# Layer 0 attention of a two-layer sequence model: one chunk of the values product in each step, turned outputs in the rotation of three PSUM banks

**Profiler page.** How to read it: one execution, slowest core, us unless ns; L and a number is a source line. 1 busy time by engine, 2 the same in 40 slices (tenths; PEclk the granted TensorE clock), 3 DMA queues, 4 the chain that set the end, 5 groups by cost and what they waited for, 6 DMA issues and landing times.

```text
span 1563.0 us, 21384 instructions
## 1 busy us (share of the span) xinstructions
PE 1285.6 (82%) x6356; PEld 769.4 (49%) x6360; DVE 865.3 (55%) x1853; ACT 761.8 (49%) x1546; POOL 329.0 (21%) x332
## 2 busy tenths in 40 slices
PE   5188868897887888889999799989999799616996
PEld 3054545453554544435565454644565354405785
DVE  4086348626741864567737676476647676384430
ACT  2086438436842862357625675356635566102231
POOL 2142224123311420131103211141103211001322
PEclk9599989998998998899999999999999899857999
DMA  6800350071008002070002700072001800401643
GB/s 213 95 1 1 70 52 1 1 105 18 1 25 97 1 5 105 1 146 17 0 1 46 143 0 0 0 137 52 0 0 30 159 0 0 145 31 41 176 142 74
DMA packets 70384, 83.30 MB, mean 53 GB/s; under 512 B 4450, under 2 KB 65714, under 8 KB 69940
## 3 DMA queue, kind: packets, MB, share of 16 engines
q1 hardware_dynamic: 66804, 76.18, 24.0%
q0 software_dynamic: 3520, 6.37, 1.9%
HBM read 44.71 MB, written 12.65 MB: 37 GB/s over the span
## 4 chain that ended last, share of the span: by engine, by line
PE 67%; DVE 8%; issue 7%; ACT 7%; DMA 5%; SPq 4%; POOL 1%; ACTq 0%; DVEq 0%; POOLq 0%
PE PS L431 8%; PE PS L415 7%; PE PS L585 6%; PE PS L907 6%; PE PS L599 4%; PE PS L763 4%; PE PS L851 4%; PE PS L1255 4%; PE PS L857 4%; PE PS L1237 3%; PE PS L403 3%; SPq L1009 3%; PE PS L405 3%; DMA kl_stack<-ring 3%; ACT ring L665 3%
## 5 line engine op out<-in xcount | busy, mean ns | idle before, releaser
L665 ACT ACTIVATE ring<-ring,negmax 128x512 f32<-128x512 f32 x256 | 176.1, 715 | 129.6 <-DVE negmax L713 127.5
L713 DVE CUSTOM_DVE_ANT_0 ring<-PS,kl_stack 128x512 f32<-128x512 f32 x256 | 165.0, 684 | 77.0 <-PE PS L574 77.0
L484 ACT ACTIVATE ring<-PS,negmax 128x512 f32<-128x512 f32 x256 | 174.2, 685 | 67.2 <-DVE negmax L511 56.4
L511 DVE TENSOR_REDUCE negmax<-PS 128x1 f32<-128x512 f32 x256 | 164.7, 682 | 40.1 <-PE PS L405 39.8
L753 POOL TENSOR_SCALAR kl_stack<-vals,tscale 128x2048 f32<-128x2048 f32 x64 | 126.3, 1975 | 267.0 <-DVE negmax L713 267.0
L585 PE MATMUL PS<-ident,ring 128*128 128x128 f32 x1024 | 144.9, 293 | 19.2 <-ACT ring L665 17.8
L585 PEld LDWEIGHTS PS<-ident,ring 128*128 128x128 f32 x1024 | 122.9, 151 | 58.4 <-ACT ring L665 29.8
L415 PEld LDWEIGHTS PS<-ident,ring 128*128 128x128 f32 x1024 | 116.7, 143 | 64.9 <-issue 41.2
L574 PE MATMUL PS<-k_stack,q_stack 97*128 97x512 bf16 x256 | 79.9, 415 | 75.1 <-DMA k_stack<-pen_rows 36.9
L415 PE MATMUL PS<-ident,ring 128*128 128x128 f32 x1024 | 139.8, 280 | 0.5
L403 PE MATMUL PS<-k_stack,q_stack 128*128 (+1 forms) x256 | 104.0, 406 | 29.2 <-DMA kl_stack<-ring 17.9
(11 more groups left out here) (172 smaller groups left out, 2269.2 us busy)
## 6 DMA issues: line engine op xcount, KB each, us to landing
q_stack<-ring SPq DMA_DIRECT2D x16, 512.0 KB, 8.2
k_stack<-ring SPq DMA_DIRECT2D x32, 256.0 KB, 7.5
kl_stack<-ring SPq DMA_DIRECT2D x32, 256.0 KB, 8.2
qk_parts<-ring SPq DMA_DIRECT2D x12, 512.0 KB, 2.9
q_stack<-qk_parts SPq DMA_DIRECT2D x24, 256.0 KB, 14.1
k_stack<-qk_parts SPq DMA_DIRECT2D x24, 256.0 KB, 15.8
q_stack<-in_L_cond_fc1s SPq DMA_DIRECT2D x4, 1024.0 KB, 5.1
q_stack<-in_L_cond_fc2s SPq DMA_DIRECT2D x4, 1024.0 KB, 8.2
```

What stands on the lines that cost most here:

```text
L484: nc.scalar.activation(p, PS[:, q, :], ACT.Exp, bias=negmax[:, s.slot % 2, q:q + 1], scale=1.0, accum_out=rsum[:, s.slot, q:q + 1]).then_i ...
L511: nc.vector.tensor_reduce(negmax[:, par, q:q + 1], PS[:, q, :], AX.X, ALU.max, negate=True).then_inc(a.mx, 1)
L665: nc.scalar.activation(p, p, ACT.Exp, bias=negmax[:, n % 2, q:q + 1], scale=-1.0).then_inc(a.ex, 1)
L713: nc.vector.tensor_tensor_reduce(probs[par][:, q * L:(q + 1) * L], PS[:, q, :], bias_ring[:, par * RB + q * L:par * RB + (q + 1) * L], -1. ...
```

**Starting point.**

| | before |
|---|---|
| median of 3 runs | 1563.08 us (1562.02 to 1564.61) |
| the profiled execution | 1565.01 us, span of its records 1563.0 us |
| PE busy | 1285.6 us, 82% |
| DVE busy | 865.3 us, 55% |
| ACT busy | 761.8 us, 49% |
| chain that ended last, by engine | PE 67%, DVE 8%, issue 7%, ACT 7%, DMA 5% |

**Task.**

```python
def _L0_cond_ref(x, torus_dist, time_emb, mask, ...):
    ...
    scores = jnp.einsum('bhqd,bhkd->bhqk', q, k) / np.sqrt(hd).astype(np.float32)
    scores = scores - torus_dist[:, None, :, :] * torus_scale[None, :, None, None]
    scores = jnp.where(pad, NEG_INF, scores)
    attn = jax.nn.softmax(scores, axis=-1)
    attn = jnp.nan_to_num(attn, nan=0.0)
    out = jnp.einsum('bhqk,bhkd->bhqd', attn, v)
    out = jnp.transpose(out, (0, 2, 1, 3)).reshape(B, L, D)
    x = x + out @ Wout
    h2 = layer_norm(x, ln2_g, ln2_b)
    x = x + (jax.nn.gelu(h2 @ W1 + b1) @ W2 + b2)
    return x
```

**Change tried.** Each step from a group's last head on has one chunk of the product with the values, between the first two and the last two turnings of the step: chunk 0 one step behind the group's last head, chunk 3 four steps behind. Turned outputs and turned normalised outputs take their turn in the rotation of the three banks instead of bank 6, in the order in which TensorE makes them (`turned0`), and the counters of free banks stand for them too. `copy_raw` follows the exponentials of the step with chunk 3, `turn_out` comes one step later ahead of the turnings, and `turn_normed` another step later between turnings 0 and 1. VectorE normalises ahead of its copy of chunk 1, ScalarE always copies chunks 0 and 2 and VectorE 1 and 3. A slot of turned probabilities is free chunk by chunk, since `pv` now counts chunks. The loops run over H + 7 steps, the last ones with no scores.

```diff
@@ -277,9 +277,7 @@
                 self.raw = sem(name + "_pv_sbuf")
                 self.ot = sem(name + "_outT")
                 self.rec = sem(name + "_rsum")
-                self.on = sem(name + "_normed")
                 self.ct = sem(name + "_normedT")
-                self.o = sem(name + "_out")
                 self.stack = sem(name + "_stack")
                 self.qk = sem(name + "_qk")
                 self.v = sem(name + "_v")
@@ -560,96 +558,115 @@
 
 
         TURN0 = (4, 5, 7)
-        COPY0_ACT = [(0, 2), (0, 2), (0, 2, 3), (0, 2)]
+        STEPS0 = H + 7
+
+        def group_of(t, lag):
+
+            head = t - lag
+            return head // 4 if 0 <= head < H and head % 4 == 3 else None
+
+        def half_of(t, lag):
+
+            head = t - lag
+            return head // 8 if 0 <= head < H and head % 8 == 7 else None
+
+        def turning_order(t):
+
+            gr, c = group_of(t, 5), half_of(t, 6)
+            here = t >= 1 and t <= H
+            return ([("out", gr)] if gr is not None else []) + ([("probs", t - 1, 0)] if here else []) + \
+                ([("normed", c)] if c is not None else []) + ([("probs", t - 1, kt) for kt in (1, 2, 3)] if here else [])
+
+        turned0 = {what: i for i, what in enumerate(w for t in range(STEPS0) for w in turning_order(t))}
+
+        def turning_bank(b, *what):
+
+            use, r = divmod(b * len(turned0) + turned0[what], len(TURN0))
+            return use, r, PS[:, TURN0[r], :]
 
         def attn0_pe(b):
             a = at[0]
             R = 6 * HD0 + 1
 
-            def scores(t):
+            def score(t, q):
                 n = b * H + t
-                for q in range(QT):
-                    if n > 0:
-                        nc.tensor.wait_ge(a.mx, (n - 1) * QT + q + 1)
-                    nc.tensor.matmul(PS[:, q, :], q_stack[0:R, t, q * P:(q + 1) * P], k_stack[0:R, t, :],
-                                     start=True, stop=True).then_inc(a.s, 1)
+                if n > 0:
+                    nc.tensor.wait_ge(a.mx, (n - 1) * QT + q + 1)
+                nc.tensor.matmul(PS[:, q, :], q_stack[0:R, t, q * P:(q + 1) * P], k_stack[0:R, t, :],
+                                 start=True, stop=True).then_inc(a.s, 1)
 
             def turn_probs(t, kt):
                 n = b * H + t
                 if kt == 0:
                     nc.tensor.wait_ge(a.ex, (n + 1) * QT)
-                use, r = divmod(n * QT + kt, 3)
+                use, r, to = turning_bank(b, "probs", t, kt)
                 if use > 0:
                     nc.tensor.wait_ge(a.free[r], use)
                 for q in range(QT):
-                    mm = nc.tensor.transpose(PS[:, TURN0[r], q * P:(q + 1) * P],
+                    mm = nc.tensor.transpose(to[:, q * P:(q + 1) * P],
                                              probs[n % 2][:, q * L + kt * P:q * L + (kt + 1) * P], ident[:, :])
                 mm.then_inc(a.t, 1)
 
             def weigh_values(gr, kt):
-                n = b * H + 4 * gr
-                if kt == 0 and b * GROUPS + gr > 0:
-                    nc.tensor.wait_ge(a.raw, b * GROUPS + gr)
-                    nc.tensor.wait_ge(a.on, b * GROUPS + gr)
-                    if (b * GROUPS + gr) // 2 > 0:
-                        nc.tensor.wait_ge(a.o, (b * GROUPS + gr) // 2)
-                use, r = divmod((n + 3) * QT + kt, 3)
-                nc.tensor.wait_ge(a.free[r], use + 1)
+                m, n = b * GROUPS + gr, b * H + 4 * gr
+                if kt == 0 and m > 0:
+                    nc.tensor.wait_ge(a.raw, m)
+                for h in range(4):
+                    use, r, _ = turning_bank(b, "probs", 4 * gr + h, kt)
+                    nc.tensor.wait_ge(a.free[r], use + 1)
                 for h in range(4):
                     mm = nc.tensor.matmul(PS[h * VW:(h + 1) * VW, 6, :], vaug[:, kt, 4 * gr + h, :],
                                           probsT0[(n + h) % SLOTS0][:, kt * L:(kt + 1) * L],
                                           start=(kt == 0), stop=(kt == QT - 1))
-                if kt == QT - 1:
-                    mm.then_inc(a.pv, 1)
+                mm.then_inc(a.pv, 1)
 
             def turn_out(gr):
-                m = b * GROUPS + gr
-                nc.tensor.wait_ge(a.raw, m + 1)
-                if m > 0:
-                    nc.tensor.wait_ge(a.on, m)
-                if m // 2 > 0:
-                    nc.tensor.wait_ge(a.o, m // 2)
+                use, r, to = turning_bank(b, "out", gr)
+                nc.tensor.wait_ge(a.raw, b * GROUPS + gr + 1)
+                if use > 0:
+                    nc.tensor.wait_ge(a.free[r], use)
                 for q in range(QT):
-                    mm = nc.tensor.transpose(PS[:, 6, q * P:(q + 1) * P], oraw[:, q * P:(q + 1) * P], ident[:, :])
+                    mm = nc.tensor.transpose(to[:, q * P:(q + 1) * P], oraw[:, q * P:(q + 1) * P], ident[:, :])
                 mm.then_inc(a.ot, 1)
 
             def turn_normed(c):
-                nc.tensor.wait_ge(a.on, b * GROUPS + 2 * c + 2)
+                use, r, to = turning_bank(b, "normed", c)
+                for gr in (2 * c, 2 * c + 1):
+                    done, at_, _ = turning_bank(b, "out", gr)
+                    nc.tensor.wait_ge(a.free[at_], done + 1)
+                if use > 0:
+                    nc.tensor.wait_ge(a.free[r], use)
                 for q in range(QT):
-                    mm = nc.tensor.transpose(PS[:, 6, q * P:(q + 1) * P], onorm[:, q, c * P:(c + 1) * P], ident[:, :])
+                    mm = nc.tensor.transpose(to[:, q * P:(q + 1) * P], onorm[:, q, c * P:(c + 1) * P], ident[:, :])
                 mm.then_inc(a.ct, 1)
 
-            for t in range(H + 1):
-                gr, j = t // 4 - 1, t % 4
+            for t in range(STEPS0):
                 if t < H:
-                    scores(t)
-                if j == 3 and gr >= 0:
-                    turn_out(gr)
-                if j == 0 and gr == 2:
-                    turn_normed(0)
-                if t >= 1:
+                    for q in range(QT):
+                        score(t, q)
+                if group_of(t, 5) is not None:
+                    turn_out(group_of(t, 5))
+                if 1 <= t <= H:
                     turn_probs(t - 1, 0)
+                if half_of(t, 6) is not None:
+                    turn_normed(half_of(t, 6))
+                if 1 <= t <= H:
                     turn_probs(t - 1, 1)
-                if gr >= 0 and j in (1, 2):
-                    weigh_values(gr, (1, 3)[j - 1])
-                if t >= 1:
+                for kt, lag in ((0, 1), (1, 2), (2, 3), (3, 4)):
+                    if group_of(t, lag) is not None:
+                        weigh_values(group_of(t, lag), kt)
+                if 1 <= t <= H:
                     turn_probs(t - 1, 2)
                     turn_probs(t - 1, 3)
-                if gr >= 0 and j in (0, 1):
-                    weigh_values(gr, (0, 2)[j])
-            for kt in range(1, QT):
-                weigh_values(GROUPS - 1, kt)
-            turn_out(GROUPS - 1)
-            turn_normed(1)
 
         def evac0(eng, b, t, kt):
             a = at[0]
             n = b * H + t
             if n >= SLOTS0:
-                eng.wait_ge(a.pv, (n - SLOTS0) // 4 + 1)
+                eng.wait_ge(a.pv, (n - SLOTS0) // 4 * QT + kt + 1)
             eng.wait_ge(a.t, n * QT + kt + 1)
-            r = (n * QT + kt) % 3
-            dst, src = probsT0[n % SLOTS0][:, kt * L:(kt + 1) * L], PS[:, TURN0[r], :]
+            _, r, src = turning_bank(b, "probs", t, kt)
+            dst = probsT0[n % SLOTS0][:, kt * L:(kt + 1) * L]
             if eng is nc.scalar:
                 nc.scalar.activation(dst, src, ACT.Copy).then_inc(a.free[r], 1)
             else:
@@ -658,7 +675,7 @@
         def attn0_act(b):
             a = at[0]
 
-            def exponentials(t, q):
+            def exponential(t, q):
                 n = b * H + t
                 nc.scalar.wait_ge(a.mx, n * QT + q + 1)
                 p = probs[n % 2][:, q * L:(q + 1) * L]
@@ -666,38 +683,32 @@
 
             def copy_raw(gr):
                 m = b * GROUPS + gr
-                nc.scalar.wait_ge(a.pv, m + 1)
+                nc.scalar.wait_ge(a.pv, (m + 1) * QT)
                 if m > 0:
                     nc.scalar.wait_ge(a.ot, m)
                 nc.scalar.activation(oraw, PS[:, 6, :], ACT.Copy).then_inc(a.raw, 1)
 
             def copy_normed(c):
+                _, r, src = turning_bank(b, "normed", c)
                 nc.scalar.wait_ge(a.ct, b * C + c + 1)
-                nc.scalar.activation(oT0[:, c, :], PS[:, 6, :], ACT.Copy).then_inc(a.o, 1)
-
-            for t in range(H + 1):
-                gr, j = t // 4 - 1, t % 4
-                mine = COPY0_ACT[(t - 1) % 4] if t >= 1 else ()
+                nc.scalar.activation(oT0[:, c, :], src, ACT.Copy).then_inc(a.free[r], 1)
+
+            for t in range(STEPS0):
                 if t < H:
```

(57 more changed lines are left out.)

**Predicted.** A loop over TensorE and ScalarE, 4.56 us a step, was taken as the bound. Groups 0.77 us longer gave 9.2 us, sequence ends 1.5, less 1.7 for slack: 1572 us predicted, range 1561 to 1578.

**After the run.** New time over old: 1.0136, so slower.

| | before | after |
|---|---|---|
| median | 1563.66 us (4 runs, 1562.02 to 1564.61) | 1584.83 us (4 runs, 1583.29 to 1586.09) |
| span of the profiled execution | 1563.0 us | 1584.1 us |
| PE / DVE / ACT busy | 1285.6 / 865.3 / 761.8 us | 1290.1 / 876.5 / 755.1 us |
| chain that ended last | PE 67%, DVE 8%, issue 7%, ACT 7% | PE 67%, ACT 10%, issue 9%, DVE 7% |

The kernel after is slower: ratio 1.0136, interval 1.0119 to 1.0154, about 21 us or 1.4%. TensorE's busy time grows by 4.5 us and VectorE's by 11.2, ScalarE's falls by 6.7; none of that makes 21 us, so most of the time lies in waits.

What follows compares the result with a forecast made beforehand.

Steps and rivals of the forecast that it cites:

- Slower, by the loop: Layer 0 attention: a loop over TensorE and ScalarE sets 4.56 us in all four steps of a group; 0.72 for slower.
- The turned output stays on the path: Layer 0 attention: ScalarE's copy after the last exponential and the turning ahead of turning 0 together add 1.04 us a group.
- The wait of chunk 0 for its own copy: Layer 0 attention: chunk 0 comes in the same step as its own copy, adding some 0.37 us of wait.
- The group: Layer 0 attention: four steps with turned output and chunk 0 wait sum to 19.65 us, 0.77 more than before.
- Two items that were said to cancel: Layer 0 attention: saved bank 6 wait for normalised outputs and their turning now inside the loop about cancel.
- The discount for an even schedule: 1.7 us taken off about 10.7 for slack that ScalarE and VectorE gain from an even schedule.
- The rest of the program only shifts: Outside the place where the change acts, the program was said only to shift in time.
- The prediction's case for a faster kernel: Even steps separate copy and exponentials: loop about 4.2 us, group about 18.2, time about 1555 us; 0.16 for faster.
- The rival on the banks: Follow-up rival, no chance given: rotating turned outputs through three banks costs; alone in the kernel before, 1575 us or more.

**Why the prediction had the direction and missed the size.**

**The main cause.** The kernel went from 1563.66 to 1584.83 us, ratio 1.0136 (1.0119 to 1.0154). Of the 21.1 us between the two traces 12.9 lie in the attention of layer 0. There every step closes a loop over TensorE and ScalarE: turnings 0 and 1 of the probabilities, the chunk of the product with the values (0.99 us), turning 2, ScalarE's copy of it, the last two exponentials, and only then the next head's turning 0. The step takes 4.58 to 4.64 us, though TensorE has only 3.92 us of work in it (turnings 1.95, chunk 1.00, scores 0.97). The change put the chunk into that loop in four steps of four instead of two. With the chunk moved behind all four turnings and nothing else changed the kernel took 1541.62 us, with it moved by one place, behind turning 2, 1543.95 us: 43 and 41 us less, and faster than the kernel before (1564.91 us beside them). With the chunk there, the change as a whole is thus a gain of 21 to 23 us, and its place ahead of turning 2 more than eats that up. A few us of these differences are TensorE's clock: at the ends of the sequences it was granted 1.00 with the chunk behind all turnings, and 0.82 to 0.86 in the kernels before and after. The 12.9 us are not the clock: in the stretch where a group takes 19.95 us instead of 18.88, it was 1.00 in both. The other large part of the 21.1 us, 5.1, lies in layer 1 and is a standstill of VectorE, told below.

**Slower, by the loop: right in kind, the step sized too short.** The prediction said that a loop over TensorE and ScalarE, and not TensorE's own work, sets the step, at 4.56 us. The trace after has 4.58 in the first sequence's first group and 4.64 from then on. Its working took the start of the turnings from the timeline and the start of the chunk from the chain of waits, 1.04 us apart; in the chain after they are 1.10 apart. With four steps in a group of heads, and three such groups in each of four sequences, 0.08 us a step is 3.8 us.

**The turned output stays on the path: right.** ScalarE's copy and its turning were put at 1.04 us a group, and the trace shows them again between the last exponential and turning 0, from 109.79 to 110.82.

**The wait of chunk 0 for its own copy: right in kind.** The added wait was put at 0.37 us; that step took 5.05 us against 4.64 for the two behind it, so 0.41.

**The group: a little short.** 19.65 us were forecast, 19.95 measured, where it had been 18.88. The missing 0.30 is the length of the loop, four times 0.08; the turned output and the wait of chunk 0 together came out as forecast.

**Two items that were said to cancel: right, nearly.** Before, the group with the turning of the normalised output took 19.48 us instead of 18.88, 0.60 more; after, with that turning inside the loop, 20.39 instead of 19.95, 0.44 more. The saved wait on the bank is thus worth 0.16 us a sequence more than the turning costs.

**The discount for an even schedule: near in size, by luck.** 1.7 us were taken off for slack that ScalarE and VectorE would gain, and no reading stood behind it. The sum without it was 10.7 and with it 9, and the attention grew by 12.9. The longer loop alone lifts 10.7 to 14.5, so about 1.6 us did come back. The traces show one place for it: the step ahead of each sequence's first chunk 0, where ScalarE no longer makes a third copy, went from 4.40 to 4.49 us down to 3.92 to 4.01. The groups themselves gained nothing.

**The rest of the program only shifts: wrong, by more than any other step.** The forecast put 9 us on top of the time before, and 21 came: 3.9 more in the attention, by the longer loop, 5.1 in layer 1 and 3.1 in the stages between and around. Without the part of layer 1 the time would have been about 1579.7 us, still a little above the range that ended at 1578, so it took the smaller misses too. Layer 1, the same text, took 870.1 us instead of 865.0. The change gives VectorE 16 copies more ahead of layer 1's loop, so its code for that loop lies further back. In the trace after VectorE stands still for about 8.4 us ahead of the first maximum of the second and of the third sequence, both times right behind the jump back to the loop's head, on nothing but issue, and instruction packets appear in the loop: 10 where there had been 1. Sixteen dead instructions put into VectorE's list in the kernel before, with no other change, brought the same two waits, the same 870.1 us in layer 1, and 5.3 us in all (ratio 1.0035, 1.0023 to 1.0047). The change with 16 copies handed back to ScalarE, and so VectorE's code where it lay before, had no such wait and 865.7 us in layer 1; it took 1578.51 us in all, though its attention of layer 0 was 4.9 us longer in the trace. The Trainium skill, "Runtime: NRT & Kernel Launch", section "Instruction fetch mechanics", says that a taken branch whose target is outside the two pages at hand "forces a DMA fetch of the target page before execution can continue"; the 10 packets within the loop and the waits of 8.4 us at its head agree with that. That it is the page border is read from there and not measured: the runs show only that the place of the code decides.

**What stays open.** About 3 us of the difference lie outside both: 0.8 ahead of the first score, 0.9 between the attention stages and 1.4 ahead of layer 1. No run was made for them; in the seven traces the stages between the attentions take from 171.8 to 176.2 us in all, without following any of the edits. The prediction's case for a faster kernel, that even steps would close the loop in about 4.2 us, was not what happened: the loop took 4.58 to 4.64.

**The rival on the banks.** Turned outputs in the rotation of three banks do cost, but not here. Put alone into the kernel before they made it 1599.76 us (ratio 1.0215, 1.0183 to 1.0247), with a wait of 2.09 us of turning 2 for VectorE, which normalises behind a copy and a maximum; that step is 1.75 us longer, about 21 us in all. The change normalises ahead of those, and its trace has no such wait. The two runs with the chunk behind turning 2 keep the rotation and are faster than the kernel before, so the rotation does not slow the change.

**What to carry to other kernels.**

Find the loop that closes from one step to the next over several engines, and put work that fills gaps behind the instruction another engine waits for: here one place in TensorE's list was worth 41 us, a few of them by the clock. A buffer brought into a rotation needs its reader early in that engine's list. Compare traces at stretches of the same granted clock. And when instructions are added to an engine's list ahead of a hardware loop, look at the waits on issue and the instruction packets inside the loop, even if the loop's text is untouched.

**What the runs showed of the hardware that was not expected.**

Sixteen small instructions, hardly any work, cost 5.3 us, with two standstills of VectorE of 8.4 us each far behind their place, at the head of the layer 1 loop. Only about 5 of these 16.8 us reached the end. In the kernel before VectorE waits there too, 2.0 and 1.8 us for the first scores, and with the standstills the two first maxima start 5.5 and 5.8 us later behind the scores, not 8.4; where the rest is made up, no run shows. All four kernels with VectorE's code in the later place had 16.3 to 16.8 us of such waits and 870.1 to 871.4 us in layer 1; the three with it in the earlier place had none and 865.0 to 867.7 us.

The same program with the same schedule ends a sequence of layer 0 in 10.7 us at a granted clock of 0.82 or in 9.1 us at 1.00, and both occur within one execution (the one with the sixteen dead instructions).
